# Attention scores with two full-width projections per group, and the row maxima subtracted in a product step of bfloat16 parts

## What was changed

Queries and keys are projected once for a group, for all eight heads: a block of 32 rows now holds two heads, one of each set, and the keys are kept in two copies, each with the other set's rows scaled to zero. The maxima are split on VectorE into three bfloat16 parts, a DMA transposes them, and TensorE multiplies them by rows of minus one and adds this to the second scores in the same bank (`lower_rows`). `turn_maxima` and `lower_queries` are gone. The orders of all engines and banks are new. The centring of the tail's weights is written with fewer operations, and the warm-up product reads a 128 x 128 tile repeated four times.

```diff
+        load_tail_weights:0 load_group:0 turn_parts:0 load_adj:0 load_adj:1 turn_parts:0.1 load_turned:2 load_group:1
...
-        warm_up:0 project:0.0 project:0.1 project:0.2 query_rows:0.0 project:0.3 project_values:0 warm_up:0.1
-        turn_maxima:0.0 query_rows:0.1 key_rows:0.0 project:1.0 project:1.1 project:1.2 turn_maxima:0.1 query_rows:1.0
...
+        warm_up:0 project:0 project:0.1 warm_up:0.1 input_product:0 query_rows:0 project:1 query_rows:0.1
+        input_product:0.1 project:1.1 input_product:0.2 project_values:0 query_rows:1 key_rows:0 lower_rows:0
...
-        w_qk = per(SETS, "w_qk", [P, 2 * P])
-        one_rows = sb("one_rows", [P, 1])
+        w_qk = sb("w_qk", [P, 2 * P])
+        of_set = sb("of_set", [P, SETS])
+        minus_ones = sb("minus_ones", [P, P], BF16)
...
-        qT = [per(SETS, f"qT{lane}_", [P, W]) for lane in range(PAIR)]
+        qT = per(PAIR, "qT", [P, W])
         kT = [per(SETS, f"kT{lane}_", [P, W]) for lane in range(PAIR)]
         v1 = per(PAIR, "v1", [P, G, HEADS, vw])
-        maxima = per(PAIR, "maxima", [P, SETS, G, SET, ROWS])
+        greatest = [per(SETS, f"greatest{lane}_", [P, G, SET]) for lane in range(PAIR)]
+        left_over = [per(SETS, f"left_over{lane}_", [P, G, SET]) for lane in range(PAIR)]
+        parts = [per(SETS, f"parts{lane}_", [P, G, SET, ROWS], BF16) for lane in range(PAIR)]
+        part_rows = [per(SETS, f"part_rows{lane}_", [P, G, P], BF16) for lane in range(PAIR)]
...
+            def turn_parts(t, r):
+
+                sp.wait_ge(parts_sb.sem, parts_sb.after(t, r + 1))
+                if t >= PAIR:
+                    sp.wait_ge(st_ps.sem, st_ps.after(t - PAIR, r + 1))
+                sp.dma_start_transpose(part_rows[t % PAIR][r][:],
+                                       parts[t % PAIR][r][:].rearrange("p g j w -> p (g j w)")).then_inc(part_rows_sb[r][t].sem, 16)
...
-            def queries(t, r):
-                act.wait_ge(qk_ps.sem, qk_ps.after(t, 2 * r + 1))
+            def queries(t, _):
+                act.wait_ge(qk_ps.sem, qk_ps.after(t, 1))
                 if t >= PAIR:
-                    act.wait_ge(st_ps.sem, st_ps.after(t - PAIR, (r + 1) * SET // AT_ONCE))
-                act.activation(qT[t % PAIR][r][:], place("qk", t, 2 * r)[:], ACT.Copy,
+                    act.wait_ge(st_ps.sem, st_ps.after(t - PAIR, SETS))
+                act.activation(qT[t % PAIR][:], place("qk", t, 0)[:], ACT.Copy,
                                scale=float(dh) ** -0.5).then_inc(q_sb.sem, 1)
 
             def keys(t, r):
 
-                act.wait_ge(rows_made, 1 + SET)
-                act.wait_ge(qk_ps.sem, qk_ps.after(t, 2 * r + 2))
+                act.wait_ge(sets_made, 1)
+                act.wait_ge(qk_ps.sem, qk_ps.after(t, 2))
                 if t >= PAIR:
-                    act.wait_ge(st_ps.sem, st_ps.after(t - PAIR, (r + 1) * SET // AT_ONCE))
-                act.activation(kT[t % PAIR][r][:], place("qk", t, 2 * r + 1)[:], ACT.Identity,
-                               bias=one_rows[:]).then_inc(k_sb[t], 1)
+                    act.wait_ge(st_ps.sem, st_ps.after(t - PAIR, r + 1))
+                act.activation(kT[t % PAIR][r][:], place("qk", t, 1)[:], ACT.Copy,
+                               scale=of_set[:, r:r + 1]).then_inc(k_sb[t], 1)
...
+            def make_sets(t, _):
+
+                dve.wait_ge(ident_made, 1)
+                dve.tensor_reduce(of_set[:], ident[:].rearrange("p (j r d) -> p r j d", r=SETS, d=dh), AX_XY,
+                                  ALU.add).then_inc(sets_made, 1)
+                dve.memset(minus_ones[:], -1.0).then_inc(minus_made, 1)
...
             def maxes(t, h):
                 r, j = divmod(h, SET)
-                dve.wait_ge(blank_made, PAIR)
                 dve.wait_ge(s_ps.sem, s_ps.after(t, h // AT_ONCE + 1))
+                dve.tensor_reduce(greatest[t % PAIR][r][:, :, j], by_graph(place("s", t, h)[:]), AX_X,
+                                  ALU.max).then_inc(max_sb.sem, 1)
+
+            def split_maxima(t, r):
+
+                top, rest, part = (a[t % PAIR][r] for a in (greatest, left_over, parts))
+                dve.wait_ge(blank_made, PAIR * SETS)
+                dve.wait_ge(max_sb.sem, max_sb.after(t, (r + 1) * SET))
                 if t >= PAIR:
-                    dve.wait_ge(m_ps.sem, m_ps.after(t - PAIR, r + 1))
-                dve.tensor_reduce(maxima[t % PAIR][:, r, :, j, 0], by_graph(place("s", t, h)[:]), AX_X,
-                                  ALU.max).then_inc(max_sb.sem, 1)
-
-            def lower_queries(t, r):
-
-                dve.wait_ge(m_ps.sem, m_ps.after(t, r + 1))
-                dve.tensor_tensor(qT[t % PAIR][r][:], qT[t % PAIR][r][:], place("m", t, r)[:],
-                                  ALU.subtract).then_inc(lower_sb.sem, 1)
+                    dve.wait_ge(part_rows_sb[r][t].sem, part_rows_sb[r][t].after(t - PAIR))
+                link(dve.scalar_tensor_tensor(part[:, :, :, 0], top[:], 1.0, top[:], ALU.mult, ALU.max))
+                dve.scalar_tensor_tensor(rest[:], top[:], 1.0, part[:, :, :, 0], ALU.mult, ALU.subtract)
+                link(dve.scalar_tensor_tensor(part[:, :, :, 1], top[:], 1.0, part[:, :, :, 0], ALU.mult, ALU.subtract))
+                dve.scalar_tensor_tensor(part[:, :, :, 2], rest[:], 1.0, part[:, :, :, 1], ALU.mult,
+                                         ALU.subtract).then_inc(parts_sb.sem, 1)
...
-            def project(t, i):
-                r, which = divmod(i, 2)
-                dst = take("qk", t, i)
-                pe.wait_ge(wqk_loaded[r], 16)
+            def project(t, which):
+                dst = take("qk", t, which)
+                pe.wait_ge(wqk_loaded, 16)
                 pe.wait_ge(xT_loaded[t].sem, xT_loaded[t].after(t))
-                pe.matmul(dst[:], w_qk[r][:, which * P:(which + 1) * P], xT[t % PAIR][:], start=True,
+                pe.matmul(dst[:], w_qk[:, which * P:(which + 1) * P], xT[t % PAIR][:], start=True,
                           stop=True).then_inc(qk_ps.sem, 1)
...
+            def block_of(j):
+                return slice(j * ROWS, (j + 1) * ROWS)
+
+            def scores(dst, held, moving, more):
+
                 for g in range(G):
                     cols = slice(g * P, (g + 1) * P)
-                    for n, d in enumerate(dst):
-                        rows = slice((first + n) * ROWS, (first + n + 1) * ROWS)
-                        ins = pe.matmul(d[:, cols], held[t % PAIR][r][rows, cols], moving[t % PAIR][r][rows, cols],
-                                        start=True, stop=True)
-                ins.then_inc(done.sem, 1)
-
-            def query_rows(t, i):
-                h = i * AT_ONCE
-                dst = [take("s", t, h + n) for n in range(AT_ONCE)]
-                pe.wait_ge(q_sb.sem, q_sb.after(t, h // SET + 1))
-                pe.wait_ge(k_sb[t], h // SET + 1)
-                scores(dst, t, h, qT, kT, s_ps)
-
-            def turn_maxima(t, r):
-                dst = take("m", t, r)
-                pe.wait_ge(max_sb.sem, max_sb.after(t, (r + 1) * SET))
-                turn(dst, lambda g: maxima[t % PAIR][:, r, g].rearrange("p j w -> p (j w)"), m_ps)
-
-            def key_rows(t, i):
-
-                h = i * AT_ONCE
-                dst = [take("st", t, h + n) for n in range(AT_ONCE)]
-                pe.wait_ge(lower_sb.sem, lower_sb.after(t, h // SET + 1))
-                scores(dst, t, h, kT, qT, st_ps)
+                    for j, d in enumerate(dst):
+                        ins = pe.matmul(d[:, cols], held[block_of(j), cols], moving[block_of(j), cols],
+                                        start=not more or g == 0, stop=not more)
+                return ins
+
+            def query_rows(t, r):
+                dst = [take("s", t, r * SET + j) for j in range(SET)]
+                pe.wait_ge(q_sb.sem, q_sb.after(t))
+                pe.wait_ge(k_sb[t], r + 1)
+                scores(dst, qT[t % PAIR], kT[t % PAIR][r], False).then_inc(s_ps.sem, 1)
+
+            def key_rows(t, r):
+
+                dst = [take("st", t, r * SET + j) for j in range(SET)]
+                pe.wait_ge(q_sb.sem, q_sb.after(t))
+                pe.wait_ge(k_sb[t], r + 1)
+                scores(dst, kT[t % PAIR][r], qT[t % PAIR], True)
+
+            def lower_rows(t, r):
+
+                pe.wait_ge(minus_made, 1)
+                pe.wait_ge(part_rows_sb[r][t].sem, part_rows_sb[r][t].after(t))
+                for j in range(SET):
+                    ins = pe.matmul(place("st", t, r * SET + j)[:], minus_ones[block_of(j)],
+                                    part_rows[t % PAIR][r][block_of(j)].rearrange("p g n -> p (g n)"), start=False, stop=True)
+                ins.then_inc(st_ps.sem, 1)
```

More of the change, by code:

```diff
@@ L12 @@
 AX_X = mybir.AxisListType.X
+AX_XY = mybir.AxisListType.XY
 CORES = 8
@@ L42 @@
 ROWS = P // SET
+PARTS = 3
 BY_POOL = 2
@@ new lines @@
```

(110 more changed lines are left out.)

262 lines of the change are left out of this document (110 added, 152 removed).

## The program it belongs to

```python
q = split_heads(x @ Wq.T); k = split_heads(x @ Wk.T); v = split_heads(x @ Wv.T)
scores = einsum('bhqd,bhkd->bhqk', q, k) / sqrt(16) + log(adj + 1e-6)[:, None]
out = softmax(scores) @ v            # heads joined
x = layernorm(x + out @ Wo.T + bo)
# then: a GRU over the graph (5 steps), a normalised graph convolution,
# and a graph product with a two-layer perceptron, each x = layernorm(x + ...)
```

## Baseline

| what | value |
|---|---|
| time, median of 3 runs | 205.84 us (205.26 to 206.02) |
| profiled execution's own time | 206.18 us |
| its span (slowest of 8 cores) | 204.3 us |
| busy: TensorE, VectorE, ScalarE, GpSimd | 190.2, 163.2, 154.2, 99.5 us |
| chain that ended last, by engine | PE 71%, DVE 7%, ACT 7%, issue 6%, DMA 4%, POOL 3% |
| transposing DMA `hn<-h` (x20), median from issue to landing | 3.1 us |
| mean granted TensorE clock, slowest core | 0.994 |

### Profiler output for the unedited kernel

How to read it: one execution, slowest core, us unless ns; L and a number is a source line. 1 busy time by engine, 2 the same in 40 slices (tenths; PEclk the granted TensorE clock), 3 DMA queues, 4 the chain that set the end, 5 groups by cost and what they waited for, 6 DMA issues and landing times.

```text
span 204.3 us, 4945 instructions; the slowest of 8 cores (202.2 to 204.3 us)
## 1 busy us (share of the span) xinstructions
PE 190.2 (93%) x1716; PEld 117.7 (58%) x1716; DVE 163.2 (80%) x376; ACT 154.2 (75%) x330; POOL 99.5 (49%) x126
## 2 busy tenths in 40 slices
PE   7999999999999999999999999999998799798861
PEld 2565567777777655565554454544554476676640
DVE  0279999989899898898979998999999965765231
ACT  2127487798968999789898979898869599955631
POOL 6000747572972679744324265136223742787631
PEclk9999999999999999999999999999999999999997
DMA  3739900100140233311562251425110600003110
GB/s 115 216 114 238 300 15 3 51 5 3 25 134 5 51 29 76 55 33 20 103 55 55 50 106 24 79 51 105 23 29 0 56 0 2 0 0 94 41 50 26
DMA packets 27975, 12.44 MB, mean 61 GB/s; under 512 B 21552, under 2 KB 26032, under 8 KB 27952
## 3 DMA queue, kind: packets, MB, share of 16 engines
q1 hardware_dynamic: 27952, 12.14, 27.2%
HBM read 5.85 MB, written 1.05 MB: 34 GB/s over the span
## 4 chain that ended last, share of the span: by engine, by line
PE 71%; DVE 7%; ACT 7%; issue 6%; DMA 4%; POOL 3%; POOLq 0%; DVEq 0%; ACTq 0%; SPq 0%
PE bank L1300 27%; PE bank L1236 9%; PE bank L1220 7%; PE bank L1176 6%; PE bank L1181 5%; DMA hn<-h 4%; PE bank L1269 4%; PE bank L1342 4%; PE bank L1388 3%; PE bank L1200 3%; ACT squares L772 2%; POOL h L671 2%; ACT w_in L691 2%; PE bank L1194 2%; PE bank L1380 2%
## 5 line engine op out<-in xcount | busy, mean ns | idle before, releaser
L1300 PE MATMUL bank<-agg,w_in 128*128 128x512 f16 x180 | 45.2, 379 | 0.0
L671 POOL TENSOR_TENSOR h<-hT,h 128x512 f16<-128x512 f32 x20 | 23.1, 1159 | 44.6 <-ACT h L796 44.4
L1300 PE MATMUL bank<-h,w_hh 128*128 128x512 f16 x180 | 44.8, 379 | 0.0
L666 POOL TENSOR_TENSOR e<-e,adj_eps 128x512 f32<-128x512 f32 x16 | 20.5, 1297 | 26.5 <-ACT adj_eps L709 16.4
L1300 PEld LDWEIGHTS bank<-h,w_hh 128*128 128x128 f16 x180 | 16.8, 98 | 17.8 <-DVE hT L1097 0.5
L1300 PEld LDWEIGHTS bank<-agg,w_in 128*128 128x128 f16 x180 | 16.5, 98 | 17.8 <-issue 2.7
L967 DVE TENSOR_REDUCE maxima<-bank 128x4 f32<-128x512 f32 x32 | 20.6, 680 | 1.9 <-PE bank L1236 1.9
L1077 DVE SCALAR_TENSOR_TENSOR bank<-bank,unscale,hn 128x512 f32<-128x512 f32 x20 | 15.1, 756 | 3.0 <-PE bank L1300 2.6
L1220 PE MATMUL bank<-xT,w_qk 128*128 128x512 f32 x32 | 16.8, 644 | 0.1
L827 ACT ACTIVATE hn<-bank,w_gru 128x512 f32<-128x512 f32 x20 | 13.6, 685 | 3.9 <-DVE bank L1077 3.7
L808 ACT ACTIVATE bank<-bank,b_half,half_unscale 128x512 f32<-128x512 f32 x20 | 14.9, 747 | 1.9 <-PE bank L1300 1.9
(11 more groups left out here) (130 smaller groups left out, 402.6 us busy)
## 6 DMA issues: line engine op xcount, KB each, us to landing
xT<-in_x_T SPq DMA_DIRECT2D x4, 256.0 KB, 3.1
x<-in_x SPq DMA_DIRECT2D x4, 256.0 KB, 7.4
adjT<-in_adj_T SPq DMA_DIRECT2D x4, 256.0 KB, 8.5
adj<-in_adj SPq DMA_DIRECT2D x4, 256.0 KB, 6.3
out<-x SPq DMA_DIRECT2D x3, 256.0 KB, 2.6
w_tail<-in_tail SPq DMA_DIRECT2D x1, 457.5 KB, 6.1
w_gru<-in_gru SPq DMA_DIRECT2D x1, 387.0 KB, 7.0
w_l<-in_L_weight_T SPq DMA_DIRECT2D x1, 320.0 KB, 5.2
```

What stands on the lines that cost most here:

```text
L666: pool.tensor_tensor(ev, ev, adj_eps[t % PAIR][:], ALU.mult).then_inc(prob_sb[1].sem, 1)
L671: pool.tensor_tensor(h16[t % LANES][:, 1, cols], hT[t][:, cols], h16[t % LANES][:, 0, cols], ALU.subtract).then_inc(hlo_sb[t], 1)
L1300: ins = pe.matmul(dst[:, 0:CW], w(a)[:, cols], state(b), start=(start and n == 0), stop=(stop and n == 2))
```

## Expected

TensorE was taken to bound the kernel between 20 and 140 us. Of its net minus 9.4 us about half, 5 us, was expected to arrive, with start and tail unchanged: 200.8 us, range 196.0 to 206.0 us.

## On the chip

New time over old: 1.0311, so slower.

| kernel | median | ratio to before, 95% interval |
|---|---|---|
| before | 205.93 us | |
| after the change | 212.51 us (212.07 to 213.15) | 1.0311 [1.0246, 1.0375] |

The change made the kernel 6.4 us slower. The profiled execution has a span of 210.7 us on the slowest core, against 204.3 us before.

A forecast was written before the change was run, and what follows sets the result against it.

The forecast's parts named there:

- TensorE bounds the kernel, so its time taken out should shorten the run as long as no other engine takes over.: Between 20 and 140 us: TensorE, busy 20.00 and 19.95 of 20 us, sets the time until another engine takes over.
- Halved projections, no turns of the maxima, a cheap product step: minus 9.4 us for TensorE.: Attention part, TensorE: projections save 6.9 us, turns 4.7 us; eight lower_rows add 2.2 us, or 7 us if not overlapping.
- an estimate of 0.28 us: Cost of one lower_rows on TensorE, four overlapping bfloat16 products of 512 columns, by the scores' factor of 3.1.
- Thirty-two tiny operations at 154 ns, 4.9 us, some 6 us with the gaps; VectorE hardly gains.: The split on VectorE: perhaps 6 us with gaps between dependent operations, against eight subtractions of 678 ns removed, 5.4 us.
- The row of 154 ns: Profile row for tiny VectorE operations, from which the forecast priced the split's thirty-two at 4.9 us.
- VectorE soon becomes the limit.: VectorE, idle 1.5 us a window on average, some 10 us over seven windows to 160 us, limits once TensorE is relieved.
- The strongest way to slower: the route over the transposing DMA stalls TensorE, 212 us.: Maxima's route 2.6 us longer; six of eight stalling TensorE lose 15.6 us; held unlikely, slower by any way 0.14.
- About half of TensorE's saving arrives, 5 us.: Whole run: of TensorE's net 9.4 us about half, 5 us, shortens the time, as VectorE soon limits.
- The start should stay.: Start of the kernel, limited by latency like the tail from 160 us on: no change expected.

## Review

### Why the prediction was wrong

The forecast was 200.8 us, within 196 to 206; the kernel took 212.5 us, against 205.9 us before.

The main cause: the maxima are now split on VectorE by four small operations per set of heads, each with two inputs from SBUF. Where they met GpSimd's long products (1.2 to 1.3 us), they lasted until the product ended: 1.15 to 1.35 us in place of 0.19 to 0.23 us. With the split left out (each maximum written as one bfloat16 part) the kernel took 205.4 us (0.9961 of the time before), so the split costs 7.1 us. With four reductions of the same size, which read one SBUF tensor each, in place of the four operations, none was long any more and the ratio to before fell from 1.0311 to 1.0018: some 6 us of the 7.1 us go with these waits, some 1 us is the work.

Point by point, the steps in short:

- "TensorE bounds the kernel, so its time taken out should shorten the run as long as no other engine takes over." Right as a condition, and the condition failed. TensorE busy fell from 190.2 to 185.3 us, and between 20 and 80 us, where it had been busy all 60 us, it then stood idle 11 us. 10.5 us of these were waits for VectorE, and VectorE's share of the chain that ended last went from 7% to 33%.
- "Halved projections, no turns of the maxima, a cheap product step: minus 9.4 us for TensorE." The net was right, though its terms were not quite: by the profile's lines the projections fell from 16.8 to 8.8 us and the turns from 5.0 us to nothing, and the product step came in with 3.6 us (0.22 us a piece in the chain, but 0.45 us busy, against an estimate of 0.28 us), 9.4 us in all. The busy sum fell by only 4.9 us, since other lines grew. The ten records of the GRU weight product went from 3.9 to 5.6 us: four of them took 2.86 us between 29.9 and 32.7 us, since the granted clock, 1.00 before, was 0.83 between 20 and 40 us, after TensorE had begun to stand idle. The scores and the products with the values grew too, by 0.9 and 0.8 us.
- "Thirty-two tiny operations at 154 ns, 4.9 us, some 6 us with the gaps; VectorE hardly gains." This is the step that failed. Their busy time was 13.2 us, and VectorE's in all went from 163.2 to 174.5 us. The price was taken from a 128 x 4 operation, and even undisturbed the 128 x 16 ones take 0.19 to 0.23 us, 6.9 us in all; the other 6.3 us are waits behind GpSimd. The row of 154 ns could not show this. What could have was the form of the new operations (two SBUF inputs) beside GpSimd's many 1.3 us products in the same stretch. Other VectorE operations grew as well: the centring's last step took 1,216 ns a piece where the old form took about 420 ns, and the layer norm's shift on 128 x 2 elements 432 ns where it took 149 ns, one of them 1.16 us beside a GpSimd product of 1.17 us.
- "VectorE soon becomes the limit." Right, and undervalued: at 19.39 of 20 us busy before the change there was hardly room between 20 and 40 us. With the split added to the kernel before, in its old order and on top of its subtractions, the operations were busy 9.3 us, only 2.3 us of it waits, and the kernel became 10.0 us slower. Added work alone is dear there too.
- "The strongest way to slower: the route over the transposing DMA stalls TensorE, 212 us." The number came, by another mechanism. With the second scores reading zeros that were ready from the start, so that nothing waited for the maxima or the DMA, the kernel took 213.1 us (1.0348 of before): no gain. The order did cover those waits.
- "About half of TensorE's saving arrives, 5 us." Not even without the split. It gave 0.4%, and with the waits for the maxima gone too 0.5% (204.9 us, 0.9953). In that last kernel TensorE still stood idle 5.0 us between 20 and 80 us, 3.9 us of it in waits for VectorE, and ran at a granted clock of 0.83 between 20 and 40 us. VectorE had not been relieved: without the split it was busy 163.0 us, against 163.2 us before, although the 5.4 us of subtractions were gone. Its other operations took the difference, among them the centring's last step with 2.0 us in place of 0.84 us and the shift with 330 ns in place of 149 ns a piece. Moving the centring in VectorE's order gave no gain (206.7 us, 1.002). How much of the missing gain is lost in the new order of steps and banks, in these longer operations or beside the new transposing DMAs is not shown; the cause of this part stays open.
- "The start should stay." This failed as well, but cost TensorE nothing: the first exponential started at 17.7 to 19.4 us on the eight cores, against 14.6 to 16.0 us before, and at 18.1 to 19.7 us with the split and the wait for the maxima both left out; TensorE was busy 17.6 of the first 20 us before and in that kernel.

### What to carry to other kernels

Price a small VectorE operation by two things: its own length on this size, and what GpSimd does in the same stretch. If it reads two tensors from SBUF and GpSimd is in long products, count up to a whole GpSimd product for each, and look for another form, or for a way to do without: here the kernel with one bfloat16 part took 205.4 us. One SBUF input is not enough by itself: the reductions stayed short, but a `tensor_scalar` of 128 x 2 elements lasted 1.26 us beside a GpSimd product (next section). Before moving work from a full engine to one that is busy 19.4 of 20 us, add up the second engine's new sum first.

In a trace, a group whose mean is far above its median is the sign: take min, median and max of the line, and lay the two engines' timelines side by side.

### What the runs showed of the hardware that was not expected

- A VectorE operation on 16 elements a row, 186 ns at its median, lasted 1,211 ns, and another 1.35 us, each ending within 0.1 us of the GpSimd product beside it. Reductions over one element, which read one SBUF tensor, stayed between 178 and 227 ns in all four lines, in the same places of the order.
- One input did not always help. In the kernel without the split and with the centring moved back in VectorE's order, a `tensor_scalar` with one SBUF tensor of 128 x 2 elements lasted as long as the GpSimd product beside it, where the kernel before took 168 ns for it:

```profile
30.96 1.26 POOL L670 TENSOR_TENSOR e<-e,adj_eps 128x512 f32<-128x512 f32 x1
...
30.99 1.26 DVE L892 TENSOR_SCALAR b_half<-b_half 128x2 f32<-128x2 f32 x1
```

- Beside GpSimd's power operation of 0.70 us on 128 x 2 elements the split's two-input operation kept its 0.19 us.
- Four products of 32 rows by 512 columns in bfloat16, one to each block of 32 rows and each into its own bank, took 0.22 us together in the chain, the same as one 16-bit product of 128 rows in the kernel before (0.65 us for three). Their records overlap: from the first start to the last end it is 0.38 us.
- After a stretch in which TensorE was busy 5.08 of 10 us, at a granted clock of 0.81, the clock between 30 and 40 us was 0.85, though TensorE was busy all 10.00 us of it, as these windows of the kernel after show:

```profile
20.00:30.00 10.00, 5.08 (x105) 4.02 (x105) 9.90 (x15) 4.20 (x9) 6.61 (x7) 0.81 0.48 112
30.00:40.00 10.00, 10.00 (x149) 6.19 (x150) 7.86 (x25) 6.34 (x12) 3.82 (x5) 0.85 0.36 93
```

These are means over the stretch of the two levels, 1.2 and 2.4 GHz. So idle time on TensorE cost a second time, in the work that followed it: four GRU weight products took 2.86 us from 29.86 us on, and two of the same took 0.81 us at 14.21 us, where the clock was 1.00.
